# A graph layer with pre-normalization: the next batch's variance ahead of an addition, and the root behind quad 2's last tile

## The chip, the cores and the metric

The kernel runs on one core of one Trainium2 chip. A core has five engines that run their own instruction streams and wait for each other through semaphores: TensorE (PE; its weight loads are listed as PEld), VectorE (DVE), ScalarE (ACT), GpSimd (POOL) and SyncE (SP), which here only issues DMAs. The metric is the device time of one execution in microseconds (us). Every number below is in us unless marked ns.

## The reference, cut to what matters

```python
def _layernorm(x, axis=-1, eps=1e-05):
    m = jnp.mean(x, axis=axis, keepdims=True)
    v = jnp.var(x, axis=axis, keepdims=True)
    return (x - m) / jnp.sqrt(v + eps)

h = jnp.maximum(_layernorm(x, axis=-1), 0.0)          # x: 100000 x 128 nodes, float32
W = relu(edge_attr @ mlp_w1 + mlp_b1) @ mlp_w2 + mlp_b2   # 25000 edges, 50 attributes
messages = W * h[dst]
agg = jax.ops.segment_sum(messages, src, num_segments=100000)
out = x + (h + agg) @ lin_w + lin_b
```

`src` is sorted. The kernel uses that the last product is linear: it writes x + h @ lin_w + lin_b for all nodes first, and then adds messages @ lin_w to the rows that `src` names.

## The kernel before, in words

**Node part.** The nodes are taken in 49 batches of 16 tiles of 128 rows. A batch lies in one of six slots of the buffer `xs` and is worked on in four quads of four tiles. For every batch:

- VectorE takes the statistics of each tile (`bn_stats`, L886), and from those of all 16 tiles it makes scale and shift in a chain of small instructions over 16 columns (`chain_steps`). The chain's steps 0 to 2 are `halves` (L834, L836), `between` (L842) and `total` (L848); `total` is the variance and signals `var_ready`. ScalarE takes the square root (`root`, L650) and signals `sd_ready`. Then come VectorE's steps 3 to 7: the reciprocal (L853), a Newton step (L858, L863, L868) and the shift (L873), which signals `rstd_ready`.
- ScalarE and POOL write the normalized tiles to `hn` (ScalarE at L662, POOL at L366). Of quads 0, 1 and 2 ScalarE does three tiles and POOL one, of quad 3 each does two (`POOL_NORM`).
- PE transposes the four tiles of a quad (`turn`, L463), ScalarE applies the relu (`relu_quad`, L646), PE multiplies by `lin_w` (`lin`, L477) into a bank that already holds `lin_b` (`open_banks`, L471), and VectorE adds the result to x in place (`add_quad`, L881). SyncE stores the batch and loads another into a slot that has come free.

The order on each engine is written out by hand in its `node_step` (and PE's, at L489). The work is staggered: while quads 2 and 3 of batch b are normalized, quads 0 and 1 go through PE; then come quads 0 and 1 of batch b + 1. VectorE's node step for batch b finishes the chain of batch b + 1 (steps 3 to 7), takes the statistics of batch b + 2 and, at its end, begins that batch's chain (`next_steps`). Around the change VectorE's order is: statistics of tiles 13 to 15, `next_steps[0]`, `next_steps[1]`, the addition of quad 2, `next_steps[2]`, and then the next node step: statistics of tiles 0 and 1 and the reciprocal.

ScalarE's node step is: quad 2's tiles with the root of the next batch between the second and the third, the relu of quad 0, quad 3's tiles, the relu of quad 1, the next batch's quad 0, the relu of quad 2, its quad 1, the relu of quad 3.

POOL's node step interleaves its normalizations with four gathers of rows `x[dst]` for the edge part (L372, an indirect DMA each): quad 2's tile, a gather, quad 3's two tiles, a gather, the next batch's quad 0, a gather, its quad 1, a gather. POOL waits for `rstd_ready` and for `turned` of the batch before.

**Ends of the node part.** Batch 0's chain is done in two halves. Batch 1's root is taken within quad 3 of batch 0. The last node step of VectorE (batch 47) has, in place of another batch's chain, the chain of the first pair of edge groups (`first_edge_steps`); its steps 3 to 7 follow behind the addition of batch 47's quad 3. ScalarE takes that pair's root (`e_root`, L708) within quad 2 of batch 48, the last, and normalizes the edge tiles at L715.

**Edge part.** 49 groups of four tiles of edges go through a similar pipeline (normalized tiles at L715, two small products, the message, the product with `lin_w`, and the comparison of targets within a window so that rows which collide are put off). POOL then adds each tile's 128 rows to the output with an indirect DMA (L409), four a group, at most three in flight; the first waits for the group's product (`y_ready`), for its targets and for the stores of the node part.

Of the kernel before, what the change touches and what calls it, by code (L numbers as in the profile page):

```python
# [28 lines left out]
QUAD = 4  # L29
# [8 lines left out]
POOL_NORM = (1, 1, 1, 2)  # L38
# [13 lines left out]
def build(nc, x, src_cols, src_rows, dst_cols, attr_t, w1, b1, w2, b2, lin_w, lin_b, y_dram, out):  # L52
# [11 lines left out]
    with ExitStack() as ctx:  # L64
# [575 lines left out]
        def _(act):  # L640
# [8 lines left out]
                act.wait_ge(var_ready, b + 1)  # L649
                nc.scalar.activation(chain[:, s, 5, :], chain[:, s, 4, :], ACT.Sqrt, scale=1.0 / D).then_inc(sd_ready, 1)  # L650

            def norm(b, s, q, between=lambda: None):

                if isinstance(b, int) and b == 0 and q < QUADS // 2:
                    act.wait_ge(first_rstd, 1)
                else:
                    act.wait_ge(rstd_ready, b + 1)
                for k in range(QUAD - POOL_NORM[q]):
                    if k == QUAD - POOL_NORM[q] - 1:
                        between()  # L660
                    t = q * QUAD + k
                    last = nc.scalar.activation(hn[:, q, k, :], xs[:, s, t, :], ACT.Identity,  # L662
                                                bias=chain[:, s, 7, t:t + 1], scale=chain[:, s, 6, t:t + 1])
                last.then_inc(hn_by_act, 1)

            H = BATCH // 2

# [7 lines left out]

            first_root()
            norm(0, 0, 0)
            second_root()
            norm(0, 0, 1)
            relu_quad(0, 0)  # L680
            norm(0, 0, 2)
            relu_quad(0, 1)
            norm(0, 0, 3, lambda: root(1, 1))
# [96 lines left out]
        def _(dve):  # L780
# [97 lines left out]
            def add_quad(b, s, q):  # L878
                dve.wait_ge(lin_done[q], b + 1)
                x_quad = xs[:, s, q * QUAD:(q + 1) * QUAD, :].rearrange("p t f -> p (t f)")  # L880
                nc.vector.tensor_tensor(x_quad, ps[:, QUADS + q, :], x_quad, ALU.add).then_inc(added[q], 1)  # L881

            def bn(s, *tiles):

                for t in tiles:
                    ins = nc.vector.bn_stats(stat[:, s, t, :], xs[:, s, t, :])  # L886
                    if t == BATCH - 1:
                        ins.then_inc(stats_ready, 1)

            def node_step(i, s, first, bn_more, instead=None, first_edge_steps=None):  # L890

                b = i * XSLOTS + s
                s1, s2 = (s + 1) % XSLOTS, (s + 2) % XSLOTS

                def stats(*tiles):
                    if bn_more:
                        bn(s2, *tiles)
                    else:
                        for t in tiles:
                            instead(t)  # L900

                steps = chain_steps(BATCH, s1, b + 1, chain_step, var_ready, sd_ready, rstd_ready)
                if bn_more:
                    dve.wait_ge(x_loaded[s2], 16 * (i + (s + 2) // XSLOTS + (1 if s2 else 0)))
                    next_steps = chain_steps(BATCH, s2, b + 2, chain_step, var_ready, sd_ready, rstd_ready)
                else:
                    next_steps = first_edge_steps
                stats(0, 1)
                steps[3]()
                stats(2)  # L910
                steps[4]()
                stats(3)
                steps[5]()
                if not first:
                    add_quad(b - 1, (s + XSLOTS - 1) % XSLOTS, 3)
                steps[6]()
                stats(4)
                steps[7]()
                stats(5, 6, 7)
                add_quad(b, s, 0)  # L920
                stats(8, 9, 10, 11, 12)
                add_quad(b, s, 1)
                stats(13, 14, 15)
                if bn_more:
                    dve.wait_ge(stats_ready, b + 3)
                else:
                    dve.wait_ge(e_stats, 2)
                next_steps[0]()
                next_steps[1]()
                add_quad(b, s, 2)  # L930
                next_steps[2]()


            steps = prep_steps()
# [31 lines left out]
            for step in chain_steps(BATCH, 1, 1, chain_step, var_ready, sd_ready, rstd_ready)[:3]:  # L966
                step()
            node_step(0, 0, True, True)
            with dve.Fori(0, ROUNDS) as i:
                for b in range(1, XSLOTS + 1):  # L970
                    node_step(i + b // XSLOTS, b % XSLOTS, False, True)
# [100 lines left out]
            for b in range(ROUNDS * XSLOTS + 1, LAST - 1):  # L1072
                node_step(b // XSLOTS, b % XSLOTS, False, True)
# [163 lines left out]
            with dve.If(slow == 1):  # L1237
                with dve.Fori(0, ET) as t:
                    n = t + 1
                    k = [0]  # L1240
# [59 lines left out]
```

## Time and profile before

| | us |
|---|---|
| median of 3 runs (lowest, highest) | 740.1 (739.84, 740.11) |
| the profiled execution | 740.59 |
| its span, from first to last instruction | 738.9 |

| engine | busy us | share of the span | instructions |
|---|---|---|---|
| PE | 551.2 | 75% | 3647 |
| DVE | 560.6 | 76% | 2503 |
| ACT | 481.8 | 65% | 1155 |
| POOL | 614.1 | 83% | 651 |

The shares are means over the whole span. The node part takes roughly the first 352 us, the edge part the rest; behind about 630 us only POOL's scatters are left. A line of the profile names an engine, the line of the program, the operation and the tile written and read. "Idle before <- X" is time in which the engine stood still ahead of the instruction, and what ended it; "issue" is such time in which nothing that the profile shows was waited for. Instructions on VectorE and ScalarE are pipelined: an instruction that does not depend on the one ahead of it is listed as starting a little before that one's end.

### The profile page before, as it was taken

The page shows a single profiled execution, that of the slowest core. Times are in us where ns is not written, and L with a number is a line of the kernel's source. Part 1 is how long each engine was busy: PE and PEld are TensorE (multiplying, and loading weights), DVE is VectorE, ACT ScalarE, POOL GpSimd, SP SyncE. Part 2 cuts the span into 40 slices and gives each one's busy share as a digit, 9 for nine tenths or more (in the row PEclk, how much of TensorE's full clock was granted, in tenths as well). Part 3 has the DMA queues.
Part 4 walks back from the last instruction along what each step waited for, and adds up shares of the span by engine and source line. Part 5 has one row for each costly group of instructions (what it writes and reads, how often), then busy time and mean ns, then how long its engine had stood idle before and what let it go on. Part 6 is the DMA issues. An engine that isn't in the chain of part 4 may idle for free.

```text
span 738.9 us, 14245 instructions
## 1 busy us (share of the span) xinstructions
PE 551.2 (75%) x3647; PEld 412.7 (56%) x3647; DVE 560.6 (76%) x2503; ACT 481.8 (65%) x1155; POOL 614.1 (83%) x651
## 2 busy tenths in 40 slices
PE   4999999999999999999989999999999300000000
PEld 3887887888788878877556566556666200000000
DVE  8999999999999999999789999999999400000001
ACT  5999999898898898998677777777777000000000
POOL 4888888888888888888688888888888888888884
PEclk9999999999999999999999999999999655555555
DMA  8799999999999999995657676667766544444332
GB/s 314 278 339 348 338 341 336 340 324 343 339 332 335 338 344 327 335 346 198 181 83 127 118 118 114 115 121 123 116 117 111 72 36 36 35 35 35 35 34 21
DMA packets 79307, 147.41 MB, mean 200 GB/s; under 512 B 9623, under 2 KB 60492, under 8 KB 66990
## 3 DMA queue, kind: packets, MB, share of 16 engines
q1 hardware_dynamic: 44574, 121.26, 47.5%
q0 software_dynamic: 34704, 25.85, 25.3%
q8 instruction: 8, 0.13, 0.1%
q14 instruction: 21, 0.17, 0.1%
HBM read 69.67 MB, written 77.40 MB: 199 GB/s over the span
## 4 chain that ended last, share of the span: by engine, by line
POOL 34%; DVE 22%; PE 21%; issue 17%; DMA 2%; ACT 2%; DVEq 1%; POOLq 0%; SPq 0%
POOL out_dram L409 17%; POOL xdst L372 10%; PE ps L477 8%; DVE eqs L992 7%; POOL hn L366 7%; PE ps L463 6%; DVE stat L886 3%; DVE stat L975 3%; PE ps L471 3%; DMA out_dram<-xdst,sidx 2%; DVE xs L881 2%; PE ps L541 1%; PE ps L557 1%; PE ps L487 1%; DVE xs L1018 1%
## 5 line engine op out<-in xcount | busy, mean ns | idle before, releaser
L409 POOL DMA_INDIRECT out_dram<-xdst,sidx x196 | 305.0, 1556 | 64.6 <-issue 53.4
L662 ACT ACTIVATE hn<-xs,chain 128x128 f32<-128x128 f32 x539 | 231.7, 484 | 2.7 <-DVE chain L873 2.3
L372 POOL DMA_INDIRECT xdst<-x_dram,dst_i x196 | 192.4, 982 | 33.0 <-issue 32.8
L477 PE MATMUL ps<-lw_sb,hT 128*128 128x128 f32 x1568 | 208.6, 276 | 0.0
L477 PEld LDWEIGHTS ps<-lw_sb,hT 128*128 128x128 f32 x1568 | 191.2, 192 | 1.7 <-issue 1.2
L886 DVE BATCH_NORM_STATS2 stat<-xs 128x6 f32<-128x128 f32 x776 | 177.3, 273 | 0.0
L881 DVE TENSOR_TENSOR xs<-ps,xs 128x512 f32<-128x512 f32 x196 | 132.8, 678 | 9.4 <-PE ps L477 9.2
L463 PE MATMUL ps<-ident,hn 128*128 128x128 f32 x784 | 125.4, 283 | 11.3 <-ACT hn L662 5.4
L366 POOL TENSOR_SCALAR hn<-xs,chain 128x128 f32<-128x128 f32 x245 | 111.2, 458 | 16.2 <-DVE chain L873 8.5
L463 PEld LDWEIGHTS ps<-ident,hn 128*128 128x128 f32 x784 | 85.4, 142 | 61.2 <-issue 31.5
L992 DVE SCALAR_TENSOR_TENSOR eqs<-ps,srcg,before 128x384 bf16<-128x384 f32 x192 | 114.5, 609 | 0.2
L646 ACT ACTIVATE hT<-ps 128x512 f32<-128x512 f32 x196 | 113.3, 579 | 0.9 <-PE ps L463 0.9
L1230 DVE CAST rsrc<-lsrc_i 128x1 f32<-128x1 int32 x1 | 0.2, 153 | 136.2 <-DMA lsrc_i<-src_rows_dram,lidx 136.2
L625 PE MATMUL ps<-ident,rsrc 128*128 128x128 f32 x1 | 0.5, 476 | 137.9 <-DVE rsrc L1214 137.9
L715 ACT ACTIVATE hne<-xdst,chain 128x128 f32<-128x128 f32 x196 | 80.4, 482 | 11.9 <-DVE chain L873 11.9
L625 PEld LDWEIGHTS ps<-ident,rsrc 128*128 128x128 f32 x1 | 0.2, 183 | 138.0 <-DVE rsrc L1214 138.0
L541 PEld LDWEIGHTS ps<-lw_sb,xs 128*128 128x128 f32 x392 | 51.1, 191 | 26.2 <-issue 21.5
L471 PE MATMUL ps<-lb_sel,ones 3*128 3x512 bf16 x196 | 59.2, 382 | 5.2 <-DVE lb_sel L938 5.2
L557 PE MATMUL ps<-xs,w_sb 128*128 128x512 f32 x98 | 54.8, 641 | 0.4 <-DVE xs L1018 0.3
L487 PE MATMUL ps<-xs,w_sb 50*128 50x512 f32 x98 | 55.0, 641 | 0.0
L975 DVE BATCH_NORM_STATS2 stat<-xdst 128x6 f32 (+1 forms) x196 | 54.8, 286 | 0.0
L541 PE MATMUL ps<-lw_sb,xs 128*128 128x128 f32 x392 | 52.1, 276 | 3.2 <-DVE xs L1018 3.2
(111 smaller groups left out, 514.6 us busy)
## 6 DMA issues: line engine op xcount, KB each, us to landing
xs<-x_dram SPq DMA_DIRECT2D x48, 1024.0 KB, 7.2
out_dram<-xs SPq DMA_DIRECT2D x48, 1024.0 KB, 4.9
y_dram<-xdst SPq DMA_DIRECT2D x49, 256.0 KB, 2.5
xs<-attr_t_dram SPq DMA_DIRECT2D x49, 100.0 KB
xdst<-x_dram,dst_i POOLq DMA_INDIRECT x196
out_dram<-xdst,sidx POOLq DMA_INDIRECT x196
xs<-x_dram SPq DMA_DIRECT2D x2, 512.0 KB, 4.5
out_dram<-xs SPq DMA_DIRECT2D x4, 256.0 KB
```

The lines of the kernel that those rows point to most:

```text
L366: last = nc.gpsimd.tensor_scalar(hn[:, q, k, :], xs[:, s, t, :], chain[:, s, 6, t:t + 1], chain[:, s, 7, t:t + 1], ALU.mult, ALU.add)
L372: nc.gpsimd.indirect_dma_start(xdst[:, t, :], None, x, bass.IndirectOffsetOnAxis(ap=dst_i[:, t:t + 1], axis=0)).then_inc(gathered_early if ...
L409: nc.gpsimd.indirect_dma_start(out, bass.IndirectOffsetOnAxis(ap=sidx[:, t:t + 1], axis=0), xdst[:, t, :], None, compute_op=ALU.add).then_ ...
L463: last = nc.tensor.transpose(ps[:, q, k * P:(k + 1) * P], hn[:, q, k, :], ident[:, :])
L471: nc.tensor.matmul(ps[:, QUADS + k, :], ones3[:, :], lb_sel[:, :, :].rearrange("p t f -> p (t f)"), start=True, stop=False, skip_group_che ...
L477: last = nc.tensor.matmul(ps[:, QUADS + q, k * P:(k + 1) * P], hT[:, q, k * P:(k + 1) * P], lw_sb[:, :], start=False, stop=(k == QUAD - 1) ...
L541: last = nc.tensor.matmul(ps[:, y_bank(g), k * P:(k + 1) * P], msg[:, gm % 2, k * P:(k + 1) * P], lw_sb[:, :], start=True, stop=True, skip ...
L646: nc.scalar.activation(hT[:, q, :], ps[:, q, :], ACT.Relu).then_inc(relu_done[q], 1)
L662: last = nc.scalar.activation(hn[:, q, k, :], xs[:, s, t, :], ACT.Identity, bias=chain[:, s, 7, t:t + 1], scale=chain[:, s, 6, t:t + 1])
L881: nc.vector.tensor_tensor(x_quad, ps[:, QUADS + q, :], x_quad, ALU.add).then_inc(added[q], 1)
L886: ins = nc.vector.bn_stats(stat[:, s, t, :], xs[:, s, t, :])
L992: last = nc.vector.scalar_tensor_tensor(out=eqs[:, k, :], in0=both[:, k * P:(k + WINDOW + 1) * P], scalar=srcg[:, gm, WINDOW + k:WINDOW + ...
```

## The change

On ScalarE, `norm` calls what it is given behind its last tile, no longer between the last two. So the root comes behind the third tile of quad 2 (and behind the second of quad 3 for batch 1, and the edge pair's root behind the third tile of the last batch's quad 2). On VectorE, step 2 of the next chain (`total`, L848, the variance) comes ahead of the addition of quad 2 and no longer behind it.

```diff
-            def norm(b, s, q, between=lambda: None):
+            def norm(b, s, q, behind=lambda: None):
...
                 for k in range(QUAD - POOL_NORM[q]):
-                    if k == QUAD - POOL_NORM[q] - 1:
-                        between()
                     t = q * QUAD + k
                     last = nc.scalar.activation(hn[:, q, k, :], xs[:, s, t, :], ACT.Identity,
                                                 bias=chain[:, s, 7, t:t + 1], scale=chain[:, s, 6, t:t + 1])
                 last.then_inc(hn_by_act, 1)
+                behind()
...
                 next_steps[0]()
                 next_steps[1]()
+                next_steps[2]()
                 add_quad(b, s, 2)
-                next_steps[2]()
```

## Rows read from the trace of the kernel before

**Rows 1.** The page's part 1: busy us, share of the span, instructions.

```profile
PE 551.2 (75%) x3647; PEld 412.7 (56%) x3647; DVE 560.6 (76%) x2503; ACT 481.8 (65%) x1155; POOL 614.1 (83%) x651
```

**Rows 2.** Waits of POOL, 16 to 352 us: us in total, times, longest.

```profile
POOL xdst L372 <- issue: 31.7, 190, 0.2
POOL hn L366 <- DVE chain L873: 0.3, 1, 0.3
```

**Rows 3.** Windows, one stretch of the node part: busy us and instructions of each engine.

```profile
200.00:250.00 50.00, 49.04 (x375) 40.29 (x374) 48.40 (x208) 45.48 (x115) 44.13 (x65) 1.00 0.95 334
```

**Rows 4.** The page's part 5, POOL's scatters: busy us, mean ns | idle before.

```profile
L409 POOL DMA_INDIRECT out_dram<-xdst,sidx x196 | 305.0, 1556 | 64.6 <-issue 53.4
```

**Rows 5.** Waits of ScalarE and VectorE in the node part, 20 to 350 us.

```profile
ACT chain L650 <- DVE chain L848: 27.9, 46, 0.8
DVE xs L881 <- PE ps L477: 8.2, 40, 0.8
```

**Rows 6.** Timeline of one batch and a pair before: start, us, instruction [idle before].

```profile
210.70 0.92 POOL L366 TENSOR_SCALAR hn<-xs,chain 128x128 f32<-128x128 f32 x2
...
214.62 0.87 ACT L662 ACTIVATE hn<-xs,chain 128x128 f32<-128x128 f32 x2
...
214.98 0.18 DVE L842 SCALAR_TENSOR_TENSOR chain<-chain 128x16 f32<-128x16 f32 x1
...
215.33 0.69 DVE L881 TENSOR_TENSOR xs<-ps,xs 128x512 f32<-128x512 f32 x1 [0.17 <-PE ps L477]
...
215.94 0.17 DVE L848 SCALAR_TENSOR_TENSOR chain<-chain 128x16 f32<-128x16 f32 x1
216.02 0.48 DVE L886 BATCH_NORM_STATS2 stat<-xs 128x6 f32<-128x128 f32 x2
216.09 0.45 POOL L366 TENSOR_SCALAR hn<-xs,chain 128x128 f32<-128x128 f32 x1
216.14 0.22 ACT L650 ACTIVATE chain<-chain 128x16 f32<-128x16 f32 x1 [0.65 <-DVE chain L848]
...
216.42 0.23 DVE L853 RECIPROCAL chain<-chain 128x16 f32<-128x16 f32 x1
...
216.64 0.57 ACT L646 ACTIVATE hT<-ps 128x512 f32<-128x512 f32 x1
...
217.72 0.32 DVE L868 SCALAR_TENSOR_TENSOR chain<-chain 128x16 f32<-128x16 f32 x1
217.74 0.90 POOL L366 TENSOR_SCALAR hn<-xs,chain 128x128 f32<-128x128 f32 x2
...
218.16 0.15 DVE L873 SCALAR_TENSOR_TENSOR chain<-chain 128x16 f32<-128x16 f32 x1
...
218.37 1.25 ACT L662 ACTIVATE hn<-xs,chain 128x128 f32<-128x128 f32 x3
...
219.82 0.45 POOL L366 TENSOR_SCALAR hn<-xs,chain 128x128 f32<-128x128 f32 x1
```

**Rows 7.** Timeline of ScalarE around batch 1's root.

```profile
13.83 0.49 ACT L662 ACTIVATE hn<-xs,chain 128x128 f32<-128x128 f32 x1
...
14.61 0.22 ACT L650 ACTIVATE chain<-chain 128x16 f32<-128x16 f32 x1 [0.29 <-DVE chain L848]
```

**Rows 8.** Timeline from the edge pair's root to the first scatter.

```profile
349.39 0.21 ACT L708 ACTIVATE chain<-chain 128x8 f32<-128x8 f32 x1 [0.63 <-DVE chain L848]
...
351.83 0.22 DVE L873 SCALAR_TENSOR_TENSOR chain<-chain 128x8 f32<-128x8 f32 x1
...
352.10 1.64 ACT L715 ACTIVATE hne<-xdst,chain 128x128 f32<-128x128 f32 x4
...
359.19 1.63 POOL L409 DMA_INDIRECT out_dram<-xdst,sidx  x1 [3.49 <-ACT xdst L746]
```

**Rows 9.** Timeline, VectorE beside a tile of POOL, near the start.

```profile
26.46 0.18 DVE L834 SCALAR_TENSOR_TENSOR chain<-stat 128x16 f32<-128x16 f32 x1
...
26.58 0.52 POOL L366 TENSOR_SCALAR hn<-xs,chain 128x128 f32<-128x128 f32 x1
```

## The prediction

> **What bounds the kernel now.** I read the busy times first. GpSimd (POOL) has the largest share, 83%, but PE, VectorE (DVE) and ScalarE (ACT) stand close behind, so a share alone decides nothing [rows 1]. Then the waits of POOL between 16 and 352 us, which is nearly the whole node part: its normalizations waited once, 0.3 us, for VectorE's shift (L873). All its other idle time, 31.7 us in 190 pieces, is put down to "issue": about 0.17 us ahead of each gather, time in which nothing else was awaited [rows 2]. So from the second batch on, the order that the program gives POOL (a gather, one or two tiles, a gather, ...) runs without a hole. From 200 to 250 us 65 instructions fill 44.13 of 50 us; at four gathers a batch of 7 us, 28 or 29 pieces of 0.17 add 4.8, and what is left, 1.1 us, is 0.04 for each hand-over back to a normalization [rows 2, 3]. In the same stretch PE is busy 49.0 and VectorE 48.4 of 50 us, so these are near their own limits too, but each shows idle time and POOL shows none that another engine could end. The node part is POOL's program, 7.0 us a batch (its pair of tiles of quad 3 starts at 210.70, the next batch's at 217.74) [rows 6].
>
> Behind the node part POOL issues 196 scatters of 1.556 us, with 53.4 us of "issue" between them; 305.0 + 64.6 us is all but the last few of the rest [rows 4]. Within that, 64.6 - 53.4 = 11.2 us are real waits, 3.49 of them for the first scatter. Both parts are POOL's, so the change can move the end in three places only: where POOL waits ahead of batch 1, where it waits for the first scatter, and where its own instructions get longer.
>
> **The change part by part.** *ScalarE, per batch.* Today quad 2 is: two tiles (214.62), a hole of 0.65 us that ends with VectorE's variance (L848 at 215.94), the root (216.14), the third tile, then quad 0's relu (216.64) [rows 6]. The hole sums to 27.9 us in 46 batches [rows 5]. After the change the third tile follows the second. Three tiles in a row take 1.25 us, so with 0.48 for the last their starts are 0.39 apart: tile 3 at 215.40, root at 215.79, 0.35 sooner than now. The tile's step of 0.39 no longer stands between root and relu, so the relu comes at 216.64 - 0.35 - 0.39 = 215.90. ScalarE has 0.74 us more in hand.
>
> *VectorE, per batch.* The variance comes ahead of the addition of quad 2, which today starts at 215.33 after 0.17 us of waiting for PE [rows 6]; such waits are 8.2 us in 40 cases, 0.2 each [rows 5]. L842 starts at 214.98 and takes 0.18; L848 needs its result; with the 0.03 us that lie between L848's end and the root that waits for it now (216.11, 216.14) it can start near 215.19 and end near 215.36. Today the statistics behind L848 start 0.08 us after it (216.02), so in PE's shadow it puts the addition off by nothing (215.27 at the earliest, while PE allows 215.33), and the 0.08 us that it took behind the addition is given back. Without the cover (VectorE late at the addition) it costs the addition up to 0.2 us (215.27 against 0.08 behind L842's start, 215.06). Bounds for VectorE: -0.08 to +0.2 us a batch; I take -0.08, since these rows are the pattern of most batches.
>
> *What is late next.* The variance is ready at 215.36, so the root no longer waits for VectorE, and its value is there near 216.01 instead of 216.36. But the reciprocal (L853) stands behind two statistics in VectorE's order; it starts at 216.42 today and near 216.34 then. The shift L873 follows at 218.16, say 218.0 to 218.1 after. ScalarE, 0.74 us ahead, reaches the next batch's quad 0 at 217.63, and that one needs L873's result, today at 218.31; it starts at 218.37 now and near 218.2 then. So the hole of 0.65 us goes from ahead of the root to ahead of this tile, with about 0.5 to 0.6 us. POOL's tile of the same quad starts at 219.82, 1.5 us behind L873 [rows 6]: a variance that comes 0.7 us sooner, or one that comes 0.2 us later, reaches POOL not at all. Node part: 0 us.
>
> *Ahead of batch 1.* Here the root's place matters, for POOL's one wait of 0.3 us is for batch 1's shift [rows 2], which hangs on the root at 14.61. That root waited 0.29 us for the variance; the first tile of quad 3 started at 13.83 [rows 7]. After the change the second tile goes first: 13.83 + 0.39 = 14.22, the root at 14.61 with the same step of 0.39, or at 14.70 if it waits out the full 0.48. Cost 0 to +0.09 us; I take +0.05. It is passed on in full, since POOL has no hole afterwards.
>
> *Into the edge part.* The last node step of VectorE moves the same way with the first edge pair's variance, and ScalarE's edge root goes behind quad 2's third tile of the last batch. Today that root waits too and starts at 349.39; ScalarE then goes on without a hole up to the edge tiles at 352.10, on which the first edge group and thus the first scatter (359.19) hang [rows 8]. Removing 0.63 us there looks like a gain. But these tiles also need the edge pair's shift, started at 351.83 for 0.22 us, so at 352.05 at the earliest; behind it stands VectorE's addition of quad 3, which PE sets. Gain 352.10 - 352.09 = 0 to 0.05 us; at most the whole 0.6 us, if that shift came earlier as well. I take -0.02.
>
> *POOL's own durations.* The one thing left. VectorE's L868 (two operands in SBUF) starts at 217.72 and takes 0.32 us, POOL's pair of tiles starts at 217.74 and takes 0.90 [rows 6]; L868 without company takes 0.15 to 0.17, as L848 does. They get in each other's way and today VectorE pays. With VectorE 0.08 us earlier, L868 starts 0.10 us ahead of POOL. The rows show both outcomes at such a distance: L848 begins 0.15 ahead of POOL's tile (215.94 against 216.09) and that tile takes its 0.45; L834 (also two operands in SBUF) begins 0.12 ahead of another (26.46 against 26.58), and that tile takes 0.52 [rows 6, 9]. Bounds per batch: -0.02 (pairs of 0.92, as at 210.70, that become 0.90) to +0.07. I take 0, by the row of one small instruction ahead of the tile, which is the nearer one.
>
> The Trainium skill (SBUF — State Buffer, section "Who interferes with whom") says that a VectorE instruction with two SBUF inputs and a GpSimd instruction that reads SBUF exclude one another, and that whoever issues first has the port for its whole instruction. That speaks against the change: L868 would hold POOL off until its own end. By that rule the sum would be 0.05 us a batch worse; the trace agrees only in part, since L868 is listed as first today and is still the one that is stretched.
>
> **The sum.** 0 (node part) + 0.05 - 0.02 + 0 = +0.03 us against the profiled execution's 740.59 us (span 738.9 and 1.7 around it). That execution stands 0.5 above the median of the runs, 740.1, so the time to expect is 740.1.
>
> **The rivals.**
> (a) *POOL pays for VectorE's earlier start.* Place: L868 against the first tile of POOL's pair; it decides from the point where VectorE's read is under way before POOL's (between 0.02 and 0.12 us ahead). Price 217.79 (0.15 after 217.64) - 217.74 = 0.05 us, by the row of 26.58 0.07 us, in 47 batches: 2.4 to 3.3 us, 742.5 to 743.4. For it: 0.52 against 0.45. Against it: L848's own row, and that VectorE would then fall back by itself to where it is now. Slower.
> (b) *ScalarE's hole is on the path.* Then 27.9 us go: 740.1 - 27.9 = 712.2. For it: the chain of the last stretch does run through it [rows 8]. Against it: not one wait of POOL for ScalarE or PE that holds it up, and ScalarE meets L873 half a microsecond later anyway. Faster.
> (c) *Less company for POOL.* VectorE's chain gets past POOL's pairs sooner, and pairs of 0.92 become 0.90 as in the row at 217.74: at most 47 x 0.02 = 0.9 us, 739.2. For it: the pair stands right where VectorE comes earlier. Against it: 0.90 is twice the single tile's 0.45, so there is hardly anything to take away. Within what can't be told.
> (d) *Nothing moves in VectorE either* (the variance can't issue before PE releases the addition): ScalarE's hole stays partly, the time is the same 740.1.
>
> **How the numbers follow.** Measurement of this kernel can tell about 0.2%, 1.5 us. Forecast (the hole moves, POOL goes on as before) 0.73; (c) 0.05 and (d) 0.04, both within 0.2%; (a) 0.11; (b) 0.03; what I have not seen 0.02 on either side. Same: 0.73 + 0.05 + 0.04 = 0.82, of the other two sides slower is 0.11 + 0.02 = 0.13 and faster 0.03 + 0.02 = 0.05. The range: unknown terms of the forecast are -0.6 (the whole edge hole) to +0.1 us (first root), with (c)'s 0.9 below instead of these and half of (a)'s price above: 739.2 to 741.7.
>
> **What would show it.** In the waits of the node part, ScalarE's root waiting for L848 falls from 27.9 us to below 3, and a wait of L662 for L873 of 20 us or more appears. VectorE's waits at the addition (8.2) spread over other quads. POOL's waits in the node part stay "issue", and the one for batch 1 stays at 0.3 to 0.4. The first scatter stays within 0.3 us of 359.2, and the scatters keep their 1.556 us; with a first scatter at 361 or later and longer tiles on POOL it would be (a), with one before 358 the forecast is wrong on the fast side.

## The result, and the profile after

| | before | after |
|---|---|---|
| median, us | 739.79 (739.19 to 740.13, 16 runs) | 741.41 (741.05 to 742.29, 16 runs) |
| profiled execution, us | 740.59 | 741.24 |
| first scatter / last scatter starts | 359.19 / 726.29 | 360.38 / 726.87 |

The changed kernel takes 1.0024 times as long (95% interval 1.0018 to 1.0031): 1.62 us slower. The intervals of the two sets of runs do not touch. The forecast of 740.1 with "no change" got the number to 1.3 us, inside its range, and the direction wrong. Some 0.3 us of that nearness is luck: 740.1 was the median of three runs, and the sixteen have 739.79.

In the changed program VectorE's lines are one lower: L833, L835, L841, L847, L852, L857, L862, L867, L872 are L834, L836, L842, L848, L853, L858, L863, L868, L873 of before, the addition is L880 and the statistics L885, and ScalarE's tiles are L660. The text below uses the numbers of before and gives the others only where a row shows them.

The waits of the node part after the change (20 to 350 us: total, times, longest), against [rows 2, 5]:

```profile
POOL xdst L372 <- issue: 31.4, 188, 0.2
ACT hn L660 <- DVE chain L872: 30.3, 46, 0.8
...
DVE xs L880 <- PE ps L477: 0.2, 1, 0.2
```

ScalarE's hole of 27.9 us at the root is gone and stands, as 30.3 us in 46 batches, ahead of the next batch's quad 0: the predicted move. POOL's waits there are still "issue" alone. And VectorE's waits for PE at the addition, 8.2 us before, are gone. That last line looks like a small improvement that the change brought; below (e11, e12) it turns out that other executions of the kernel before have next to none either.

The groups of the page (its part 5), against [rows 4]:

```profile
L409 POOL DMA_INDIRECT out_dram<-xdst,sidx x196 | 304.7, 1555 | 64.5 <-issue 54.3
...
L366 POOL TENSOR_SCALAR hn<-xs,chain 128x128 f32<-128x128 f32 x245 | 112.2, 461 | 16.2 <-DVE chain L872 8.5
```

The scatters are the same. POOL's normalized tiles take 461 ns each; 112.2 us in all, where the page of before has 111.2 (458 ns). One batch after the change, in the timeline (start, us, instruction), against [rows 6]:

```profile
211.06 0.90 POOL L366 TENSOR_SCALAR hn<-xs,chain 128x128 f32<-128x128 f32 x2
...
215.97 0.28 DVE L833 SCALAR_TENSOR_TENSOR chain<-stat 128x16 f32<-128x16 f32 x1
...
216.29 0.18 DVE L841 SCALAR_TENSOR_TENSOR chain<-chain 128x16 f32<-128x16 f32 x1
216.42 0.49 POOL L366 TENSOR_SCALAR hn<-xs,chain 128x128 f32<-128x128 f32 x1
216.50 0.20 DVE L847 SCALAR_TENSOR_TENSOR chain<-chain 128x16 f32<-128x16 f32 x1
216.62 0.68 DVE L880 TENSOR_TENSOR xs<-ps,xs 128x512 f32<-128x512 f32 x1
...
217.91 0.48 DVE L857 SCALAR_TENSOR_TENSOR chain<-chain 128x16 f32<-128x16 f32 x1
...
218.10 0.90 POOL L366 TENSOR_SCALAR hn<-xs,chain 128x128 f32<-128x128 f32 x2
```

Three things are to be seen. First, POOL's tile of quad 2 (216.42) takes 0.49, not the 0.45 of [rows 6]; VectorE's L841 and L847, both with two operands in SBUF, lie on either side of its start. It is 0.48 to 0.50 us in 43 of the 49 batches. In the profile of before it is that long once (0.50), 0.52 or 0.53 three times near the two ends, and 0.45 or 0.46 in the 45 others. Second, POOL's step, pair to pair, is 218.10 - 211.06 = 7.04. Third, VectorE as a whole stands elsewhere against POOL. In [rows 6] its L868 started 0.02 us ahead of POOL's pair; here it is L857, two instructions earlier in the chain, at 217.91, 0.19 ahead, and it takes 0.48 (L858 took 0.18 on average before, see below). VectorE is not earlier against POOL than before, as forecast, but later, by about a microsecond.

To have a name for that: the **phase** of VectorE is the start of L834 (L833) less the start of POOL's pair of tiles of quad 3 in the same batch. Here it is 215.97 - 218.10 = -2.13, and it stays within -2.08 and -2.22 from the batch at 35 us to the one at 345 us. In [rows 6]'s execution it was about -2.37 between 42 and 63 us and about -3.1 from 84 us on.

### The profile page after: what moved, and what is told of

The parts are those of the page before. It is cut to its first block, busy times and chain, and to the rows that moved or that the text cites. A ratio compares the mean times of both kernels' runs of the same rounds, so it can differ in the third digit from the quotient of the medians.

```text
span 739.5 us, 14245 instructions
## 1 busy us (share of the span) xinstructions
PE 559.0 (76%) x3647; PEld 416.3 (56%) x3647; DVE 567.5 (77%) x2503; ACT 480.9 (65%) x1155; POOL 614.7 (83%) x651
## 4 chain that ended last, share of the span: by engine, by line
DVE 55%; POOL 18%; issue 14%; PE 5%; DMA 3%; ACT 2%; DVEq 1%; SPq 0%; POOLq 0%
DVE stat L885 19%; POOL out_dram L409 18%; DVE xs L880 12%; DVE eqs L991 6%; DVE chain L857 3%; DVE stat L974 3%; DMA out_dram<-xdst,sidx 2%; DVE chain L852 1%; DVE chain L835 1%; PE ps L541 1%; DVE chain L867 1%; PE ps L557 1%; DVE chain L847 1%; PE ps L487 1%; ACT hne L714 1%
## 5 line engine op out<-in xcount | busy, mean ns | idle before, releaser
L660 ACT ACTIVATE hn<-xs,chain 128x128 f32<-128x128 f32 x539 | 227.3, 483 | 33.6 <-DVE chain L872 32.9
L477 PE MATMUL ps<-lw_sb,hT 128*128 128x128 f32 x1568 | 212.9, 279 | 0.0
L885 DVE BATCH_NORM_STATS2 stat<-xs 128x6 f32<-128x128 f32 x776 | 177.0, 272 | 0.0
L880 DVE TENSOR_TENSOR xs<-ps,xs 128x512 f32<-128x512 f32 x196 | 132.2, 674 | 1.7 <-PE ps L477 1.7
L463 PE MATMUL ps<-ident,hn 128*128 128x128 f32 x784 | 128.2, 287 | 4.6 <-ACT hn L660 4.4
L366 POOL TENSOR_SCALAR hn<-xs,chain 128x128 f32<-128x128 f32 x245 | 112.2, 461 | 16.2 <-DVE chain L872 8.5
L463 PEld LDWEIGHTS ps<-ident,hn 128*128 128x128 f32 x784 | 83.5, 142 | 56.2 <-ACT hn L660 25.8
```

Of the source, the lines that this page charges most:

```text
L366: last = nc.gpsimd.tensor_scalar(hn[:, q, k, :], xs[:, s, t, :], chain[:, s, 6, t:t + 1], chain[:, s, 7, t:t + 1], ALU.mult, ALU.add)
L463: last = nc.tensor.transpose(ps[:, q, k * P:(k + 1) * P], hn[:, q, k, :], ident[:, :])
L477: last = nc.tensor.matmul(ps[:, QUADS + q, k * P:(k + 1) * P], hT[:, q, k * P:(k + 1) * P], lw_sb[:, :], start=False, stop=(k == QUAD - 1) ...
```

## The experiments

The theory under test from the first runs on (T, where an expectation names it by a letter): a phase later than before brings VectorE's two-operand instructions around POOL's tile of quad 2, which costs POOL 0.04 us a batch, and the new order holds VectorE in that phase. What it was set against: ScalarE's new order is the cause; the new order is slower by itself wherever it runs; or it is the start of the edge part. "Step" is the time from one of POOL's pairs to the next in the node part, as a mean. All ratios are against the kernel before, on the same chip.

**e1, VectorE's half alone.**

```diff
                 next_steps[1]()
+                next_steps[2]()
                 add_quad(b, s, 2)
-                next_steps[2]()
```

> Only the VectorE half: the variance (L848) ahead of the addition of quad 2, the root stays between quad 2's last two tiles. Theory T (VectorE's order): the variance directly behind L842 must wait for its result, which costs VectorE about 0.13 us a batch when it is late; VectorE stays in a late phase (L834 some 2.1 us ahead of POOL's pair of tiles instead of 3.1), its L858 is stretched to 0.4 to 0.5 us by POOL's pair in nearly every batch, and its L842 and L848 lengthen POOL's tile of quad 2 from 0.45 to 0.48 or 0.49. So nearly the whole loss shows: 741.0 to 741.8, ratio 1.0015 to 1.003. Rival R1 (the root's place on ScalarE does it, since it delays the root in late batches): as before, 739.8, ratio 1.000.

741.31 us (741.00 to 742.12, 10 runs), ratio 1.0023 (1.0014 to 1.0033): the whole loss. Phase -2.1 to -2.2, POOL's tiles 112.3 us in all, first scatter 360.49. One of its batches (timeline, lines numbered as before):

```profile
209.55 0.49 POOL L366 TENSOR_SCALAR hn<-xs,chain 128x128 f32<-128x128 f32 x1
209.62 0.17 DVE L848 SCALAR_TENSOR_TENSOR chain<-chain 128x16 f32<-128x16 f32 x1
...
211.02 0.50 DVE L858 SCALAR_TENSOR_TENSOR chain<-chain 128x16 f32<-128x16 f32 x1
...
211.23 0.90 POOL L366 TENSOR_SCALAR hn<-xs,chain 128x128 f32<-128x128 f32 x2
```

The same picture as after the change, with ScalarE's order of before.

**e2, ScalarE's half alone** (`norm` with `behind`, VectorE as before).

> Only the ScalarE half: the root behind quad 2's last tile, the variance stays behind the addition. Theory T: VectorE's phase as before (L834 3.1 us ahead of POOL's pair in steady state), POOL's step 7.01 us, 739.5 to 740.1, ratio 1.000. Rival R1: 741 or more, ratio 1.0015 to 1.003.

739.31 us (739.13 to 740.41, 11 runs), ratio 0.9998 (0.9989 to 1.0007). ScalarE's edit costs nothing. The time was met, the phase was not: it was expected where the profile of before has it (-3.1) and was found at -2.36, with a step of 6.99 instead of 7.01. So there are at least three phases, and the profiled execution of before may not be the usual one.

**e3, the new order only from batch 13 on.** Both halves, but VectorE keeps the old place of step 2 in the first thirteen batches.

```diff
+                if ahead:
+                    next_steps[2]()
                 add_quad(b, s, 2)
-                next_steps[2]()
+                if not ahead:
+                    next_steps[2]()
...
+            with dve.Fori(0, 2) as i:
+                for b in range(1, XSLOTS + 1):
+                    node_step(i + b // XSLOTS, b % XSLOTS, False, True, ahead=False)
+            with dve.Fori(2, ROUNDS) as i:
```

> The changed kernel, but VectorE keeps the old order (variance behind the addition) in batches 0 to 12 and takes the new one from batch 13 on, when the old order has brought it into its early phase (L834 3.1 us ahead of POOL's pair). Theory T with a trap (two phases that each hold themselves: in the early one VectorE waits for PE at the addition, so the variance is free there): the early phase stays to the end, POOL's step is 7.01, 739.3 to 740.1. Rival R2 (no trap, the new order drifts to the late phase from any start because its VectorE work no longer fits): L834 goes from -3.1 to -2.1 within some ten batches, POOL's step returns to 7.03 to 7.04, about 740.8 to 741.2.

739.44 us (739.09 to 739.74, 11 runs), ratio 0.9995 (0.9986 to 1.0004). The old order has brought VectorE to -2.36 by batch 13, and under the new order it stays there for the other 35 batches, with a step of 6.99 and a first scatter at 358.32. The new order is not slower by itself; what differs from the changed kernel is only where VectorE stood when it began. The time was met; the phase expected was -3.1. One of its batches under the new order:

```profile
215.19 0.17 DVE L841 SCALAR_TENSOR_TENSOR chain<-chain 128x16 f32<-128x16 f32 x1
...
215.39 0.17 DVE L847 SCALAR_TENSOR_TENSOR chain<-chain 128x16 f32<-128x16 f32 x1
...
215.68 0.46 POOL L366 TENSOR_SCALAR hn<-xs,chain 128x128 f32<-128x128 f32 x1
```

Both instructions are over before POOL's tile of quad 2 begins. From this phase the old order has L848 stretched to 0.29 beside that tile (e11 below); the new one pays for waiting on L841 but escapes the stretching. That balance is read from the rows, and no run isolates it.

**e4, one tile less for POOL.** The kernel before with `POOL_NORM = (1, 1, 1, 1)`: ScalarE does three tiles of quad 3.

> The kernel before with one tile of quad 3 moved from POOL to ScalarE (POOL four tiles a batch, ScalarE twelve). POOL's work falls to 6.56 us a batch. Reading B (POOL's program bounds the node part, and PE at 6.9 is next): step 6.85 to 6.95 us, 735 to 738. Reading P (PE, VectorE and ScalarE in lockstep set 7.0 and POOL only fits in): step 7.0 or more, 739.8 or slower; ScalarE has 0.65 us of hole for 0.39 us more.

736.85 us (736.56 to 737.04, 5 runs), ratio 0.9961 (0.9947 to 0.9974). Step 6.90, and POOL's waits, 20 to 345 us, now name VectorE beside the 31.4 us of issue:

```profile
POOL hn L366 <- DVE chain L873: 15.6, 47, 0.3
```

A tile of 0.45 us is taken off POOL. Some 0.08 of it comes back, since quad 2's tile now takes 0.53 in 47 batches; 0.09 of the step is gained, and 0.33 a batch is waiting for the shift. So POOL did bound the node part, with VectorE's chain about a tenth of a microsecond behind it. That is why their phase can matter at all: neither gets away from the other.

**e5, the reciprocal a statistic earlier.** The whole change, and the chain's steps 3 and 4 each one statistic earlier.

```diff
-                stats(0, 1)
+                stats(0)
                 steps[3]()
-                stats(2)
+                stats(1)
                 steps[4]()
-                stats(3)
+                stats(2, 3)
                 steps[5]()
```

> The changed kernel with VectorE's reciprocal behind the first of the two statistics that stood ahead of it (order: statistics 0, reciprocal, 1, L858, 2 and 3, L863), which the earlier root allows. Theory T with the trap: what holds the late phase is L858 at 0.19 to 0.21 us ahead of POOL's pair, where it is stretched to 0.45 to 0.5 us. Moved about 0.2 us ahead it should be stretched less (0.15 to 0.35), VectorE gains 0.1 to 0.3 us a batch on POOL and leaves the late phase; POOL's quad 2 tile is back at 0.45, its step at 7.00, time 739.2 to 740.2. Rival R2 (the new order needs more VectorE time whatever the place of L858): late phase and 741.0 to 741.8 as with the change.

739.93 us (739.10 to 740.39, 11 runs), ratio 1.0005 (0.9996 to 1.0014). VectorE's two-operand instructions meet POOL's pair at other distances; it passes the late phase (-2.04 at 28 us, -2.34 at 35) and reaches -3.06 at 56 us; POOL's tiles of quad 2 are back at 0.45. The loss is gone with the new order kept. Its step is 6.99: the phase of -3.1 is not by itself slower than -2.36.

**e6, one statistic less.** The whole change; from batch 13 on the statistics of tile 12 are left out, so that VectorE has some 0.2 us less to do a batch (the scales of the output are then computed from one tile's old statistics).

```diff
-                stats(8, 9, 10, 11, 12)
+                stats(8, 9, 10, 11, *([] if light else [12]))
```

> The changed kernel; from batch 13 on VectorE leaves out the statistics of one tile in each batch (tile 12, an old value is used), some 0.2 us a batch of VectorE work. Theory T: VectorE leaves the late phase (L834 -2.1 us to POOL's pair) a few batches after batch 13 and ends at -2.4 or -3.1, POOL's quad 2 tile goes from 0.49 to 0.45 us there; 12 of the 47 batches still cost 0.03 us, so 739.3 to 740.4. Theory L (POOL's longer step has nothing to do with VectorE's load): 741.0 to 741.8.

739.83 us (739.50 to 741.03, 11 runs), ratio 1.0006 (0.9997 to 1.0015). L834 comes 0.1 to 0.2 earlier at once (-2.32 at 112 us), because a statistic ahead of it is gone, but the rest of the chain stays where the late phase has it for three more batches (L857 0.19 to 0.21 ahead of the pair, quad 2's tile at 0.48 or 0.49). From 134 us on it has left: the tile takes 0.45 or 0.46, and the phase is -2.55 from 141 to 316 us and -2.36 in the last batches. The late phase holds against a shorter VectorE for a while, but not for good.

**e7, the mirror of e3.** The new order up to batch 12, the old one from batch 13.

> The mirror of the switch at batch 13: the new order of VectorE in batches 0 to 12, the old one (variance behind the addition) from 13 on, root behind on ScalarE throughout. Theory T with the trap: at batch 12 VectorE is in the late phase (L834 -2.1 us); with the old order, which passed this phase in two batches in the kernel before, it leaves at once and reaches -2.4 by batch 16; time 739.3 to 740.3. Theory H (any order stays in the phase in which it starts): -2.1 to the end, 740.8 to 741.6.

739.53 us (739.35 to 740.39, 11 runs), ratio 1.0002 (0.9993 to 1.0011). The timeline at the change of order:

```profile
105.40 0.43 DVE L857 SCALAR_TENSOR_TENSOR chain<-chain 128x16 f32<-128x16 f32 x1
...
105.59 0.92 POOL L366 TENSOR_SCALAR hn<-xs,chain 128x128 f32<-128x128 f32 x2
...
111.53 0.16 DVE L847 SCALAR_TENSOR_TENSOR chain<-chain 128x16 f32<-128x16 f32 x1
...
112.31 0.15 DVE L857 SCALAR_TENSOR_TENSOR chain<-chain 128x16 f32<-128x16 f32 x1
...
112.59 0.91 POOL L366 TENSOR_SCALAR hn<-xs,chain 128x128 f32<-128x128 f32 x2
```

In the last batch of the new order L857 starts 0.19 ahead of POOL's pair and takes 0.43. In the first of the old one the variance comes behind the addition (111.53), L857 starts 0.28 ahead of the pair, 0.09 earlier, and takes 0.15: it is done before POOL's pair begins. From the next batch on the phase is -2.36. Together e3 and e7 show both directions: the old order does not hold VectorE in the late phase, and under the new one it doesn't fall back into it from -2.36.

**e8, e2 with one tile less for POOL.**

> The ScalarE half of the change (root behind quad 2's last tile, variance behind the addition) with one tile of quad 3 moved from POOL to ScalarE, against e4, the same move on the kernel before (736.85, step 6.90, POOL then waits 0.33 us a batch for L873). With ScalarE busier its holes are gone, so the root's place should matter little: if VectorE's chain (reciprocal behind two statistics) sets L873, 736.5 to 737.2 as e4; if the root is late in that kernel (it starts without a wait, 0.04 us after the variance, in 27 of 47 batches), moving it behind one more tile costs up to 0.3 us a batch, 738 to 742.

736.82 us (736.29 to 736.88, 5 runs), ratio 0.9964 (0.9950 to 0.9977): the same as e4, with the same step of 6.90. ScalarE's edit is worth nothing there either.

**e9, the whole change with one tile less for POOL.**

> The whole change with one tile of quad 3 moved from POOL to ScalarE, against the same move on the kernel before (736.85 us, step 6.90) and on the ScalarE half alone (736.82). POOL is no longer the bound there; it waits for L873, the end of VectorE's chain. If VectorE's extra 0.13 us a batch (L848 behind L842 with nothing between) is real, it stands on the path now: step 6.95 to 7.03, 738.5 to 742. If the cost of the change lay in POOL's longer tiles alone, nothing is left of it: 736.5 to 737.2.

733.01 us (726.09 to 734.60, 8 runs), ratio 0.9915 (0.9903 to 0.9928). The expectation falls. It did not see that with POOL out of the way the variance ahead of the addition is a gain. In e4 POOL waited 15.6 us for the shift; in the profiled execution here (726.82 us, one of the two short ones) 2.1 us:

```profile
POOL hn L366 <- DVE chain L872: 2.1, 8, 0.3
```

Its steps are mostly 6.65, with three stretches of two to four batches at 6.80 to 6.90, and between 100 and 300 us ScalarE is busy 199.1 of 200 us. Two neighbouring timelines show what the order does there. e4:

```profile
212.95 0.19 DVE L834 SCALAR_TENSOR_TENSOR chain<-stat 128x16 f32<-128x16 f32 x1
...
213.18 0.32 DVE L842 SCALAR_TENSOR_TENSOR chain<-chain 128x16 f32<-128x16 f32 x1
...
214.20 0.27 DVE L848 SCALAR_TENSOR_TENSOR chain<-chain 128x16 f32<-128x16 f32 x1
214.40 0.28 DVE L886 BATCH_NORM_STATS2 stat<-xs 128x6 f32<-128x128 f32 x1
```

e9:

```profile
213.57 0.20 DVE L833 SCALAR_TENSOR_TENSOR chain<-stat 128x16 f32<-128x16 f32 x1
...
213.80 0.18 DVE L841 SCALAR_TENSOR_TENSOR chain<-chain 128x16 f32<-128x16 f32 x1
214.01 0.23 DVE L847 SCALAR_TENSOR_TENSOR chain<-chain 128x16 f32<-128x16 f32 x1
...
214.77 0.47 DVE L885 BATCH_NORM_STATS2 stat<-xs 128x6 f32<-128x128 f32 x2
```

From the chain's first step to the statistics behind the addition it is 214.40 - 212.95 = 1.45 us in e4 and 214.77 - 213.57 = 1.20 in e9: the same instructions, 0.25 less. The two stretched ones (0.32 and 0.27 against 0.18 and 0.23) differ by 0.18. POOL's tile beside them (212.94 and 213.68) takes 0.53 and 0.54. That is read from the rows, and no run isolates it. The runs of e9 spread over 8.5 us, far more than any other kernel's here; that its executions differ in how many batches they spend at 6.65 and at 6.8 to 6.9 is likely, but only one was profiled.

**e10, e5's order with one tile less for POOL.**

> The order of e5 (variance ahead, root behind, reciprocal behind one statistic) with one tile of quad 3 moved from POOL to ScalarE. L873 comes about 0.4 us sooner in that order, so POOL's wait of 0.33 us for it should go. If that wait was the bound in the kernel with POOL's tile moved alone, the step falls from 6.90 to between 6.8 and 6.88 and the time to 733 to 736.5. If VectorE's own work is the bound (it is busy 98 to 99% there), its step stays at 6.9 or grows by up to 0.13 us: 736.5 to 742.

728.54 us (727.96 to 729.02, 4 runs), ratio 0.9851 (0.9837 to 0.9866): 1.5% faster than the kernel before, and the best median of all (two of e9's eight executions were shorter). The expectation (733 to 736.5) had the sign and 30 to 60% of the size. Step 6.73, first scatter at 347.15, and no such spread as e9's. One stretch of it (windows: length, then busy us and instructions of PE, PEld, DVE, ACT, POOL, clock, DMA share, GB/s), against [rows 3]:

```profile
200.00:250.00 50.00, 50.00 (x389) 42.21 (x390) 49.45 (x215) 50.00 (x128) 43.11 (x60) 1.00 0.96 350
```

ScalarE has no idle time left and VectorE 0.55 us. (PE's 50.00 says little here: after the change it is 50.00 as well.) The scatters follow as before, with 54.0 us of issue between them, so that the first of them is 12.0 us earlier than in the profile of before and the last 12.7.

**e11 and e12, the kernel before, two looks more.** Nothing is changed.

> The kernel before, profiled once more. Its profiled execution took 740.59 us, above all its unprofiled ones (739.19 to 740.13), and has VectorE in the early phase (L834 3.1 us ahead of POOL's pair, step 7.01) from batch 10 on. If the early phase is the rarer one and the middle one (L834 2.4 us ahead, step 6.99) the usual one, this execution shows the middle phase to the end and takes 739.1 to 739.8. If the early phase belongs to this kernel, it shows again, with 740.0 to 740.6.

> The same once more, for the same question: middle phase and 739.1 to 739.8, or early phase and 740.0 to 740.6.

739.66 and 740.35 us. Both settle at -2.36 at 42 us and stay there, with steps of 7.00. The phase is the middle one of the two expected, but the time of e12 lies in the range expected for the other (740.0 to 740.6): the time of one execution doesn't tell the phase. The execution profiled for the prediction was at the same place between 42 and 63 us, then slipped to -3.1 and stayed. It took 740.59, more than each of the 16 timed runs beside the change (at most 740.13). VectorE's waits for PE at the addition, 20 to 350 us, and one batch of e11, at the place where [rows 6] stand:

```profile
DVE xs L881 <- PE ps L477: 0.9, 2, 0.7
```

```profile
215.17 0.68 DVE L881 TENSOR_TENSOR xs<-ps,xs 128x512 f32<-128x512 f32 x1
215.59 0.45 POOL L366 TENSOR_SCALAR hn<-xs,chain 128x128 f32<-128x128 f32 x1
215.77 0.29 DVE L848 SCALAR_TENSOR_TENSOR chain<-chain 128x16 f32<-128x16 f32 x1
...
216.69 0.35 DVE L858 SCALAR_TENSOR_TENSOR chain<-chain 128x16 f32<-128x16 f32 x1
...
217.17 0.35 DVE L863 SCALAR_TENSOR_TENSOR chain<-chain 128x16 f32<-128x16 f32 x1
217.22 0.89 POOL L366 TENSOR_SCALAR hn<-xs,chain 128x128 f32<-128x128 f32 x2
```

This addition has no wait for PE ahead of it, L848, L858 and L863 are all stretched, and POOL's tile still takes its 0.45.

## Where the 1.6 us come from

Which instructions pay is seen in the groups of VectorE's lines between 100 and 300 us (28 batches; us, mean ns). Before, in the execution of the prediction:

```profile
L868 DVE SCALAR_TENSOR_TENSOR chain<-chain 128x16 f32<-128x16 f32 x28 | 8.4, 301 | 0.0
L858 DVE SCALAR_TENSOR_TENSOR chain<-chain 128x16 f32<-128x16 f32 x28 | 5.2, 184 | 0.0
```

Before, e11:

```profile
L858 DVE SCALAR_TENSOR_TENSOR chain<-chain 128x16 f32<-128x16 f32 x28 | 9.9, 352 | 0.0
L863 DVE SCALAR_TENSOR_TENSOR chain<-chain 128x16 f32<-128x16 f32 x28 | 9.3, 334 | 0.0
```

After:

```profile
L857 DVE SCALAR_TENSOR_TENSOR chain<-chain 128x16 f32<-128x16 f32 x28 | 13.2, 470 | 0.0
```

Three phases, and each time others of VectorE's instructions are stretched (L867 has 171 ns after the change, against L868's 301). What POOL pays in each (the step is the mean of 28 batches from 105 us on):

| execution | phase | POOL's step | quad 2's tile | pairs, batch 1 to 48 | first scatter |
|---|---|---|---|---|---|
| before, of the prediction | -2.37, then -3.1 | 7.014 | 0.45 | 329.93 | 359.19 |
| before, e11 | -2.36 | 6.995 | 0.45 | 328.94 | 358.25 |
| before, e12 | -2.36 | 6.997 | 0.45 | 329.27 | 358.72 |
| after | -2.1 | 7.035 | 0.49 | 330.86 | 360.38 |

The executions of before differ by 0.9 us among themselves at the first scatter, so a loss of 1.6 rests on the sets of runs and not on a pair of profiles. What e11, whose 739.66 stands near the median of before, adds is where it arises: POOL loses 330.86 - 328.94 = 1.92 us in 47 batches, 0.04 each. The mean of quad 2's tile in those 28 batches is 0.486 after the change and 0.449 in e11, which is 0.037 of the 0.040 by which the steps differ; all POOL's tiles together take 112.2 us, and 110.5 (456 ns each) in e11. Another 0.2 or 0.3 us come at the edge part, where the first scatter is 2.13 later; of these 2.1 us 1.5 are left at the last scatter (726.87 against 725.37), and the scatters' waits for one another shrink from 4.5 to 3.1 us. The profiled times differ by 741.24 - 739.66 = 1.58, the medians by 1.62.

The longer tile comes with the moved instruction. After the change L841 starts 0.12 to 0.14 ahead of quad 2's tile and L847 0.07 to 0.09 behind its start. In the kernel before, at 33.5 us (below), L842 stands 0.14 ahead of the tile in the same way, but L848 comes only when the tile is over, and the tile takes its 0.45. In two batches after the change (at 174 and 195 us) L847 is the one that is held, 0.22 us in place of 0.17 to 0.20, and there the tile takes 0.45. What decides which of the two is held isn't seen in the rows.

How the new order holds VectorE there is seen in a batch near the start. The kernel before, in the prediction's own execution:

```profile
33.53 0.17 DVE L842 SCALAR_TENSOR_TENSOR chain<-chain 128x16 f32<-128x16 f32 x1
...
33.67 0.45 POOL L366 TENSOR_SCALAR hn<-xs,chain 128x128 f32<-128x128 f32 x1
...
34.22 0.17 DVE L848 SCALAR_TENSOR_TENSOR chain<-chain 128x16 f32<-128x16 f32 x1
...
34.70 0.23 DVE L853 RECIPROCAL chain<-chain 128x16 f32<-128x16 f32 x1
...
35.01 0.15 DVE L858 SCALAR_TENSOR_TENSOR chain<-chain 128x16 f32<-128x16 f32 x1
...
35.31 0.90 POOL L366 TENSOR_SCALAR hn<-xs,chain 128x128 f32<-128x128 f32 x2
```

And after:

```profile
33.48 0.18 DVE L841 SCALAR_TENSOR_TENSOR chain<-chain 128x16 f32<-128x16 f32 x1
...
33.62 0.49 POOL L366 TENSOR_SCALAR hn<-xs,chain 128x128 f32<-128x128 f32 x1
33.69 0.17 DVE L847 SCALAR_TENSOR_TENSOR chain<-chain 128x16 f32<-128x16 f32 x1
...
34.78 0.23 DVE L852 RECIPROCAL chain<-chain 128x16 f32<-128x16 f32 x1
...
35.08 0.51 DVE L857 SCALAR_TENSOR_TENSOR chain<-chain 128x16 f32<-128x16 f32 x1
...
35.29 0.90 POOL L366 TENSOR_SCALAR hn<-xs,chain 128x128 f32<-128x128 f32 x2
```

L842 (L841) starts within 0.05 us of the same time, but the reciprocal comes 34.70 - 33.53 = 1.17 behind it under the old order and 34.78 - 33.48 = 1.30 under the new one. L847 has to wait for L841's result (0.21 from start to start), and here nothing covers that: VectorE isn't waiting for PE. Those 0.13 us decide whether L858 ends ahead of POOL's pair (35.01 + 0.15 against 35.31) or runs into it (35.08, 0.21 ahead of 35.29) and is held until 35.59, 0.30 into the pair. Held so, VectorE arrives in the next batch where it was; not held, it gains a quarter of a microsecond on POOL (-2.11 here, -2.38 in the next batch) and stays at -2.37 or -2.38 for the next four batches. This account of the holding is read from the rows; e5 and e7 fit it, and no run changes the 0.13 us alone.

## Why the prediction was right and wrong

- **Right: what bounds the node part.** POOL's program does; e4 confirms it, and shows how near VectorE's chain stands behind it (0.09 us a batch).
- **Right: ScalarE's hole moves and is worth nothing.** It stands at the next batch's first tile with 30.3 us, 0.66 a batch where 0.5 to 0.6 was forecast; e2 has the same time as before. The root of batch 1 starts at 14.66, between the 14.61 and 14.70 of the working, and POOL's wait for that shift is 8.5 us over the whole start, as before.
- **Wrong: POOL's own durations, "I take 0".** This is the term of the sum that failed. Measured, it is +0.04 us a batch, within the bounds of -0.02 to +0.07. In 47 batches that is 1.9 us of POOL's time; the sets of runs show 1.6. The weighing was done at L868 and POOL's pair, where VectorE stood in [rows 6]; the price is paid at POOL's tile of quad 2, beside L842 and L848. The rows that were weighed also hold more than was read from them: in the batch of [rows 9] not only L834 but L836 (26.57) and L842 (26.68) start within 0.12 us of the tile that takes 0.52, and L848's tile of 0.45 has one such instruction beside it.
- **Wrong: "Bounds for VectorE: -0.08 to +0.2 us a batch; I take -0.08, since these rows are the pattern of most batches."** This is the step on which that term rested, since it put VectorE 0.08 us earlier against POOL. VectorE came to stand later: a quarter of a microsecond later than in e11 and e12, a microsecond later than in [rows 6]. The rows were the pattern of most batches of that one execution. In e11 and e12 there is hardly a wait for PE at quad 2's addition (0.9 us in all) to hide L848's dependence in, and the price is the 0.13 us seen at 33.5 us. The bound held; the choice inside it did not. The batches at 26 and 35 us of the very trace from which the prediction was made showed other distances, and only [rows 9] was taken from them.
- **Wrong by 0.2 to 0.3 us: the edge part, "I take -0.02".** The first scatter is 1.19 us later than in [rows 8], 0.93 of it from POOL's steps.
- **Rival (a), chance 0.11, is what happened in kind**: POOL pays for VectorE's two-operand instructions. Its place was another, its direction too (VectorE is later against POOL, not earlier), and its price was 0.04 a batch, not 0.05 to 0.07; hence 741.4 and not 742.5 to 743.4. The argument against it, that VectorE "would then fall back by itself to where it is now", fails: under the same new order it stays at -2.1 in the changed kernel and at -2.36 in e3. Where it settles depends on where it comes from.
- **The test that was set** (POOL's tiles unchanged and a first scatter within 0.3 us of 359.2, or at 361 or later) left a gap, and 360.38 fell into it.

The Trainium skill (SBUF — State Buffer, section "Who interferes with whom") has the two-operand rule, and by it the change was suspect. The runs bear out that such pairs hinder each other: L857 takes 0.37 to 0.51 us beside POOL's pair in the changed kernel, and 0.15 in e7 where it ends ahead of it. The rule that whoever issues first keeps the port they don't bear out, as far as listed starts tell the order: at 35.08 L857 is listed 0.21 us ahead of POOL's pair and is the one that is held.

What stays open: why executions of the same kernel before settle in different phases (-2.36 in e11 and e12, -3.1 in the prediction's), how often each comes, why the step is 7.01 in the prediction's execution when e5 at the same phase has 6.99, and the spread of e9.

## What to carry to other kernels

Two engines whose programs take almost the same time per batch, and which hinder one another, can lock into a phase, as here; an edit of 0.1 us can choose the phase, and so cost or gain in a place that it doesn't touch. So before a price is read from one batch, look at the same pair of instructions in every batch and in a second profiled execution: if the distances differ, there are several patterns, and each needs its own sum. And where one engine bounds, take work off it first: the reordering that lost 0.2% with POOL full gained once POOL had one tile less a batch (0.4% faster than the kernel before without it, 0.85% with it, and 1.5% with the reciprocal a statistic earlier as well).

## What was not expected of the hardware

- A gather issued by POOL stretches VectorE's two-operand instructions as its tiles do. In e11 L858 at 216.69 takes 0.35 with POOL's gather (216.20 to 217.18) as its only company on POOL (mean 352 ns over 28 batches), and L848 beside the tile at 215.59 takes 0.29, against 0.15 to 0.17 alone. Not every place beside a gather costs that: in [rows 6]'s execution L858, which starts close to the gather's own start, has 184 ns.
- The hindrance is uneven. VectorE's instruction of 0.15 us becomes 0.28 to 0.51, held until 0.24 to 0.31 us into POOL's pair, or until POOL's single tile is over (L848 at 215.77 in e11). POOL's tile of 0.45 becomes 0.48 to 0.50 after the change, 0.53 in 47 batches of e4 and 0.52 to 0.55 in as many of e8 and e10, where three of VectorE's two-operand instructions (L834, L836, L842) start beside it. In the late phase POOL's pair, beside which VectorE loses the most, keeps its 0.89 to 0.92.
- The same program settles on one of several steps and keeps it for tens of batches: 7.00 or 7.01 us for the kernel before. The variance ahead of the addition runs at 7.04 in the changed kernel and at 6.99 in e3.
